# A graph layer on one core: SyncE's first loads ahead of the scales, a ring of 33 places, ten tiles by single rows, 40 tiles gathered by TensorE

### What does this kernel compute?

```python
h = relu(layernorm(x))                              # x: 6250 nodes x 96
node = bn(relu(h @ W_node + b_node))                # bn: mean and variance over all rows
edge = bn(relu(edge_attr @ W_edge + b_edge))        # 100,000 edges, 4 attributes each
message = concat([h[src], h[dst], edge], axis=1)    # 288 columns
message = bn(relu(message @ W_msg + b_msg))
out = x + segment_sum(message, dst, 6250) + node    # the edges come sorted by dst; src is random
```

### Which lines change?

GpSimd's tiles: `NEAR` grows from nine groups (36 tiles) to ten (40), spread over 123 groups from group 60 on. `FAR` is groups 188 and 190 and the first two tiles of group 192 (ten tiles, before eight); GpSimd gathers the other two tiles of group 192. Of the 128 partitions ScalarE loads the single rows of 70 (before 88) and SyncE those of 58 (before 40), SyncE two a group from the first group on. The part of the ring that is used again has 33 places (before 31), and the buffer of TensorE's gathered rows moves out of the ring, into the edge statistics. SyncE no longer waits for `main_ready` ahead of the loop's loads. VectorE makes `dst_at` ahead of the edge statistics' sum, and waits for the zeroed `agg` behind the constants and not ahead of them.

```diff
-LATE = 31
+LATE = 33
-FAR = tuple(range(NG - BODY - 2, NG - BODY))
-FAR_T = len(FAR) * TPG
-FAR_BY_ACT = 88
+FAR = (188, 190, 192)
+MIXED, MIXED_T = FAR[-1], 2
+FAR_T = (len(FAR) - 1) * TPG + MIXED_T
+FAR_END = FAR[0] - 2
+FAR_BY_ACT = 70
-NEAR_G = 9
+NEAR_G = 10
-NEAR_AT, NEAR_SPAN = 57, 126
+NEAR_AT, NEAR_SPAN = 60, 123
...
+        near = edge_st[:, :, :, :].rearrange("p k g s -> p (k g s)")[:, 0:NEAR_BUFS * TPG * C]
...
-            return [g for g in range(RAW, NG) if g not in NEAR + FAR]
+            return [g for g in range(RAW, NG) if g not in NEAR + FAR or g == MIXED]
...
-            sp.wait_ge(p1_lin, UNITS)
             sp.wait_ge(q_stored, 16 * NQ)
             sp.wait_ge(rel_stored, 16 * 6)
-            sp.wait_ge(main_ready, 1)
             sp.wait_ge(flag_ready, 1)
...
-                    for n in far_part(g, FAR_P1, (P - FAR_BY_ACT) * FAR_T, 0):
+                    for n in far_part(g, FAR_P1, (P - FAR_BY_ACT) * FAR_T, 2):
...
             dve.wait_ge(p1_stat, UNITS)
+            dve.wait_ge(p_kept, NQ + RAW)
+            dve.wait_ge(cols_in, 32)
+            V.tensor_tensor(dst_at[:, 0:NTILES].rearrange("p (g t) -> p g t", t=TPG),
+                            dst_c[:, :].rearrange("p (g t) -> p g t", t=TPG),
+                            base_c[:, :].unsqueeze(2).to_broadcast([P, NG, TPG]), ALU.subtract).then_inc(ramp_kept, 1)
             for k in range(3):
                 last = V.bn_aggr(four[:, k, :], edge_st[:, k, :, :].rearrange("c g s -> c (g s)"))
...
             V.memset(fold[:, :], 0.0)
-            dve.wait_ge(agg_zeroed, 32)
-            dve.wait_ge(rel_stored, 16 * 6)
             V.memset(hm[:, :, :, HW - 1:HW], 1.0)
-
-            dve.wait_ge(p_kept, NQ + RAW)
-            dve.wait_ge(cols_in, 32)
-            V.tensor_tensor(dst_at[:, 0:NTILES].rearrange("p (g t) -> p g t", t=TPG),
-                            dst_c[:, :].rearrange("p (g t) -> p g t", t=TPG),
-                            base_c[:, :].unsqueeze(2).to_broadcast([P, NG, TPG]), ALU.subtract).then_inc(ramp_kept, 1)
             dve.wait_ge(shift_made, 1)
...
+                dve.wait_ge(agg_zeroed, 32)
                 V.tensor_copy(window_ramp, ramp).then_inc(ramp_kept, 1)
```

More of the change, by code:

```diff
@@ L152, in graph_layer @@
         hots = late[:, 0:near_at].bitcast(bf16).rearrange("p (k b e) -> p k b e", k=HOT_BUFS, b=HOT_B)
-        near = late[:, near_at:near_at + NEAR_BUFS * TPG * C]
-        near_at += NEAR_BUFS * TPG * C
-        assert STAGES * PART_B * C <= near_at
         near_f = late[:, near_at:near_at + 2 * GROUP].rearrange("p (k e) -> p k e", k=2)
@@ L158, in graph_layer @@
         near_at += 2 * GROUP
+        assert STAGES * PART_B * C <= near_at
         assert near_at <= parts_at
@@ L167, in graph_layer @@
         xs = sb("xs", [P, 4, 2 * GROUP], bf16)
-        src_idx = sb("src_idx", [P, NTILES], i32)
+        src_idx = sb("src_idx", [P, NTILES + FAR_T], i32)
         bases = sb("bases", [1, NG + len(q_first_tiles())], i32)
@@ L202, in graph_layer @@
         ln_w = ln_buf[:, 1, :].rearrange("p (s b) -> p s b", s=6)
-        far = ln_buf[:, :, :].rearrange("p a f -> p (a f)")[:, 0:FAR_T * C]
+        far = ln_buf[:, :, :].rearrange("p a f -> p (a f)")[:, 0:len(FAR) * TPG * C]
         ident_b = sb("ident_b", [P, P], bf16)
@@ L222, in graph_layer @@
         flag = sb("flag", [1, 1], i32)
+        far_idx = src_idx[:, NTILES:NTILES + FAR_T]
         ln_rstd, ln_mean, ln_shift = ln_w[:, 3, :], ln_w[:, 4, :], ln_w[:, 5, :]
@@ L409, in far_before @@
         def far_before(g):
-            return sum(f <= g for f in NEAR + FAR)
+            return sum(f <= g for f in NEAR + FAR if f != MIXED)
         def slot(g):
@@ L421, in pool_groups, with by_gather, gathers_to @@
         def pool_groups():
-            return [g for g in range(RAW, NG) if g not in NEAR + FAR]
+            return [g for g in range(RAW, NG) if g not in NEAR + FAR or g == MIXED]
+        def by_gather(g):
+            return tiles(0, g) - (MIXED_T if g == MIXED else 0)
+        def gathers_to(m):
+            return sum(16 * by_gather(pool_groups()[n]) for n in range(m % 4, m + 1, 4))
         def part_blocks(c):
@@ L471, in due @@
             def due(h):
-                late = (rows - first - early * BACKLOG) * (h - BACKLOG) // (FAR[0] - BODY - BACKLOG)
+                late = (rows - first - early * BACKLOG) * (h - BACKLOG) // (FAR_END - BACKLOG)
                 return first + (early * h if h <= BACKLOG else early * BACKLOG + late)
-            return range(due(g), due(g + 1)) if g < FAR[0] - BODY else ()
+            return range(due(g), due(g + 1)) if g < FAR_END else ()
         def far_indices(engine, p):
-            at_tile = FAR[0] * TPG
             _, at_node = nc.values_load_multi_w_load_instructions(
-                src_idx[p:p + 1, at_tile:at_tile + FAR_T], [engine], min_val=0, max_val=N,
+                far_idx[p:p + 1, 0:FAR_T], [engine], min_val=0, max_val=N,
                 skip_runtime_bounds_check_because="a node of an edge, below N by the kind of input")
@@ L689, in _ @@
                             k = tile // TPG
-                            sp.wait_ge(pre_added, RING - LATE)
+                            sp.wait_ge(low_made, PARTS)
                             wait(sp, near_hot, (k - 1) * TPG * HOTS)
@@ L696, in _ @@
             with sp.Else():
+                sp.wait_ge(main_ready, 1)
                 for k in range(2):
@@ L720, in gather, with row_gather @@
                     tile = g * TPG + t
-                    row_gather(slot(g) * TPG + t, table, src_idx[:, tile:tile + 1], done)
-            def row_gather(tile, table, idx, done):
+                    if g != MIXED:
+                        row_gather(ring, slot(g) * TPG + t, table, src_idx[:, tile:tile + 1], done)
+                    elif t >= MIXED_T:
+                        row_gather(far, FAR.index(g) * TPG + t, table, src_idx[:, tile:tile + 1], done)
+            def row_gather(rows, at, table, idx, done):
                 nc.gpsimd.indirect_dma_start(
-                    out=ring[:, tile * C:(tile + 1) * C], out_offset=None, in_=table,
+                    out=rows[:, at * C:(at + 1) * C], out_offset=None, in_=table,
                     in_offset=bass.IndirectOffsetOnAxis(ap=idx, axis=0)).then_inc(done, 16)
@@ L746, in _ @@
                     if n >= 4:
-                        pool.wait_ge(gather_done[n % 4], 64 * (n // 4))
+                        pool.wait_ge(gather_done[n % 4], gathers_to(n - 4))
                     gather(g, p_table, gather_done[n % 4])
@@ L758, in _ @@
                     for t in range(TPG):
-                        row_gather(t, p_table, src_idx[:, t:t + 1], gen_rows)
-                        row_gather(TPG + t, q_table, gen_i[:, t:t + 1], gen_rows)
+                        row_gather(ring, t, p_table, src_idx[:, t:t + 1], gen_rows)
+                        row_gather(ring, TPG + t, q_table, gen_i[:, t:t + 1], gen_rows)
         @block.scalar
         def _(act):
-            act.dma_start(src_idx[:, RAW * TPG:NTILES], src_cols[:, RAW * TPG:NTILES]).then_inc(src_in, 16)
+            act.dma_start(src_idx[:, RAW * TPG:], src_cols[:, RAW * TPG:]).then_inc(src_in, 16)
             act.dma_start(pk[:, :], packed).then_inc(consts_in, 16)
@@ L1406, in add_gathered @@
                     dve.wait_ge(pre_summed, g + 1)
+                    if g >= RAW and (g not in NEAR + FAR or g == MIXED):
+                        m = g - RAW - far_before(g)
+                        dve.wait_ge(gather_done[m % 4], gathers_to(m))
                     if g in NEAR:
@@ L1411, in add_gathered @@
                     elif g in FAR:
-                        dve.wait_ge(far_in[g - FAR[0]], 16 * P * TPG)
-                        rows = far[:, (g - FAR[0]) * (TPG * C):(g - FAR[0] + 1) * (TPG * C)]
-                    else:
-                        if g >= RAW:
-                            m = g - RAW - far_before(g)
-                            dve.wait_ge(gather_done[m % 4], 64 * (m // 4) + 16 * tiles(0, g))
+                        k = FAR.index(g)
+                        dve.wait_ge(far_in[k], 16 * P * (MIXED_T if g == MIXED else TPG))
+                        rows = far[:, k * (TPG * C):(k + 1) * (TPG * C)]
+                    else:
                         rows = ring[:, slot(g) * (TPG * C):slot(g) * (TPG * C) + n]
@@ L1596 @@
         "x_t": x.T,
-        "src_cols": src_pad.reshape(IDX_W, TILE).T,
+        "src_cols": _np.concatenate([src_pad.reshape(NTILES, TILE), *(src_pad.reshape(NG, TPG, TILE)[g] for g in FAR)]).T[
+            :, 0:NTILES + FAR_T],
         "src_near": _np.stack([src[g * GROUP:(g + 1) * GROUP] for g in NEAR]),
```

### What does the profiler show before the change?

One profiled execution on the slowest core, in us unless ns is written; L12 is line 12 of the kernel. 1 busy time (PEld: TensorE's weight loads), 2 busy tenths in 40 slices (PEclk: granted clock), 3 DMA queues, 4 the chain that ended last, 5 costly groups with the idle time before them and its releaser, 6 DMA issues.

```text
span 953.0 us, 22364 instructions
## 1 busy us (share of the span) xinstructions
PE 812.3 (85%) x5759; PEld 635.9 (67%) x5759; DVE 723.4 (76%) x1718; ACT 353.2 (37%) x629; POOL 698.2 (73%) x742
## 2 busy tenths in 40 slices
PE   2744998985599988999999999998888798798777
PEld 1603673221499867888888888887676686577663
DVE  8576747999466788888898988887687686777435
ACT  3742468775255565222322322222222222222220
POOL 6777777777776777777777777777777777777770
PEclk9855577555699999999999999999999999999899
DMA  9576544446433543322223233333223323233223
GB/s 303 131 271 177 136 111 106 130 118 168 101 73 76 131 98 74 73 57 64 63 64 71 63 68 63 72 63 74 54 59 70 64 60 75 61 66 63 60 53 106
DMA packets 88328, 90.24 MB, mean 95 GB/s; under 512 B 56042, under 2 KB 65204, under 8 KB 88073
## 3 DMA queue, kind: packets, MB, share of 16 engines
q1 hardware_dynamic: 62449, 50.87, 19.2%
q0 software_dynamic: 23616, 36.32, 18.6%
q10 hardware_dynamic: 2136, 1.62, 0.6%
HBM read 70.86 MB, written 14.54 MB: 90 GB/s over the span
## 4 chain that ended last, share of the span: by engine, by line
PE 41%; POOL 22%; issue 15%; DVE 6%; DMA 6%; ACT 5%; SPq 3%; ACTq 1%; DVEq 1%; POOLq 0%
POOL ring L724 22%; PE pd L1091 9%; PE pb L1104 9%; PE pc L1074 8%; PE pc L958 4%; DMA ring<-p_table,src_idx 3%; PE pa L1054 2%; ACT r_sb L840 2%; PE pb L1002 2%; PE pa L1002 2%; DMA big_a<-zeros 2%; PE pd L1023 2%; ACT ring L784 1%; DVE edge_st L1305 1%; PE pd L952 1%
## 5 line engine op out<-in xcount | busy, mean ns | idle before, releaser
L724 POOL DMA_INDIRECT ring<-p_table,src_idx x690 | 652.5, 946 | 214.3 <-issue 200.0
L1091 PE MATMUL pd<-hm 128*97 128x129 f32 (+4 forms) x1564 | 323.1, 289 | 2.1 <-ACT hm L890 2.1
L1074 PE MATMUL pc<-w3q,r_sb 128*128 128x96 f32 x1564 | 285.3, 265 | 28.3 <-DVE hm L1395 14.1
L1074 PEld LDWEIGHTS pc<-w3q,r_sb 128*128 128x128 f32 x1564 | 251.4, 193 | 48.1 <-issue 38.4
L1104 PE MATMUL pb<-ring 128*128 128x288 bf16 x1764 | 238.9, 286 | 27.8 <-DVE ring L1473 16.8
L1473 DVE TENSOR_TENSOR ring<-ring,pb 128x896 bf16<-128x896 f32 x252 | 261.6, 1079 | 0.0
L880 ACT ACTIVATE r_sb<-pa 128x512 f32<-128x512 f32 x196 | 116.6, 595 | 379.4 <-PE pa L1054 246.3
L1104 PEld LDWEIGHTS pb<-ring 128*128 128x128 bf16 x1764 | 168.4, 98 | 90.4 <-DVE ring L1473 42.5
L1419 DVE TENSOR_TENSOR pc<-pc,ring 128x384 f32<-128x384 f32 x194 | 108.9, 562 | 134.8 <-DMA ring<-p_table,src_idx 77.3
L1091 PEld LDWEIGHTS pd<-hm 128*97 128x97 f32 x1564 | 198.6, 167 | 3.0 <-ACT hm L890 3.0
L890 ACT ACTIVATE hm<-pc 128x384 f32<-128x384 f32 x196 | 95.7, 488 | 83.6 <-DVE pc L1419 78.9
(11 more groups left out here) (146 smaller groups left out, 470.6 us busy)
## 6 DMA issues: line engine op xcount, KB each, us to landing
ln_buf<-p_table ACTq DMA_DIRECT2D x704, 0.4 KB
ring<-p_table,src_idx POOLq DMA_INDIRECT x690
hm<-x_stack SPq DMA_DIRECT2D x94, 90.0 KB
xs<-x_stack SPq DMA_DIRECT2D x98, 72.0 KB
w3q<-q_table SPq DMA_DIRECT2D x394, 11.2 KB
x_stack<-ring SPq DMA_DIRECT2D x6, 980.0 KB, 5.7
ln_buf<-p_table SPq DMA_DIRECT2D x320, 0.4 KB
ring<-in_x_nodes SPq DMA_DIRECT2D x5, 480.0 KB, 9.2
```

The source lines that it names most:

```text
L724: nc.gpsimd.indirect_dma_start(out=ring[:, tile * C:(tile + 1) * C], out_offset=None, in_=table, in_offset=bass.IndirectOffsetOnAxis(ap=id ...
L1074: last = nc.tensor.matmul(pc[:, j % 2, t * C:(t + 1) * C], r_sb[:, j % 2, t * TILE:(t + 1) * TILE], w3q[:, j, t * q_per_group(g) // TPG, : ...
L1091: last = nc.tensor.matmul(pd[0:M1, j % 2, WIN - window(g):HW], hm[:, j, t, WIN:HW], hm[:, j, t, WIN - window(g):HW], start=(t == 0), stop= ...
```

### What were the times without the change?

| | before |
|---|---|
| median of the runs | 954.26 us |
| the profiled execution, its own time | 954.81 us |
| its span | 953.0 us |
| TensorE busy (matmul) | 812.3 us, 85% |
| VectorE busy | 723.4 us, 76% |
| GpSimd busy | 698.2 us, 73% |
| ScalarE busy | 353.2 us, 37% |
| GpSimd idle before its gathers of p, no releaser shown | 200.0 us |
| chain that ended last, by engine | PE 41%, POOL 22%, issue 15%, DVE 6%, DMA 6%, ACT 5% |

### What was predicted before the run?

The prediction took GpSimd's gathers to set the loop's end: 7.5 us for six gathers plus 3.9 us for the ring stall make 11.4 us, so 954.3 - 11.4 = 942.9 us, predicted as 943, between 939 and 951 us.

### What happened to the run time?

Change in run time: +1.3%.

The change makes the kernel slower: 966.61 us (963.7 to 968.56, four runs) against 953.0 us (the median of four runs of the kernel before; three of them gave the 954.26 us above), a ratio of 1.013 with a 95% interval of 1.0105 to 1.0156. The profiled execution took 963.7 us, its span is 961.9 us.

A forecast was written before the change was run, and what follows sets the result against it.

The forecast's parts named there:

- GpSimd's six gathers: GpSimd's gathers in the loop: 684 left of 690, at 1.25 us each, taking 7.5 us off the path.
- one stall at the ring: GpSimd's one long wait for a place of the ring, 308.85 instead of 304.9 us: all 3.9 us should go.
- The earlier start: Ahead of the loop: TensorE starts some 4 us earlier, which counts only through GpSimd's stall at the ring.
- 260 more single-row loads on SyncE, two a group from the start, could slow the early groups a little: Early loop groups: a counter-effect of the added row loads on SyncE, given no size in us.
- TensorE would catch up near group 150: With about 0.25 us more per group, the loop catches up with GpSimd near group 150, not 125, before the end.
- The four tiles: Four more tiles of 49 matmuls on TensorE: 26.5 us more there, and as much more one-hot building on VectorE.
- the slack: VectorE's waits for gathered rows from about 607 us on, 77.3 us in all, with GpSimd setting the loop's end.
- TensorE, or SyncE in front of it, never catches up: Slower case: 26.5 us of matmuls come onto the path against 11.4 saved, about 969 us; slower by over 0.5%: 0.07.

### Why was the prediction wrong?

**GpSimd's six gathers were right, and half of its stall.** The forecast took six gathers (7.5 us) and one stall at the ring (3.9 us) off a chain that GpSimd sets, 943 us in all. With the change GpSimd starts its last gather at 920.3 us instead of 929.6, 9.3 of the 11.4 us; the stall only halved, from 4.16 to 2.16 us, as the early groups came late: with SyncE's early row loads left out, GpSimd waited at most 0.3 us for a place. With all of SyncE's single-row loads in the loop left out, the last gather started at 918.3 us and the time was 943.4 us, the number forecast.

**The earlier start was right and worth nothing here.** The forecast let TensorE start the loop some 4 us earlier. Its first product starts 6.5 us earlier. VectorE came to the end of the statistics 2.7 us sooner, at 229.3 instead of 232.0 us; this point differs between the profiled executions of all the kernels here, 226.5 to 233.2 us, so only about 3.8 us are the change's. The early groups then lost it again.

**The step that failed: "260 more single-row loads on SyncE, two a group from the start, could slow the early groups a little", and with it that TensorE would catch up near group 150.** This term stood without a duration, and it is the main cause of the slower kernel: the row loads fill SyncE's queue. The loads of q, which every group's products need, go through the same queue in order. One row takes 0.41 us of it from start to start and the reading of ten node numbers 1.26 us, so with the numbers' share a row costs over half a microsecond. Early, a pair of groups took SyncE 4.8 us on average from 242 to 300 us; TensorE starts a group's edge products every 1.89 us in the kernel before, 3.8 us a pair.

Late, four loads of q (1.9 us) and three to four rows a group held TensorE back again: ten groups from 850 to 900 us, 13 when those rows were left out. TensorE never caught up, VectorE's 77.3 us of waits for gathered rows in the kernel before went to nothing, and the loop ended after GpSimd.

Taking all 495 rows out of the loop made the change's 966.6 us 943.4, 23.2 us less (22 by the ratios to the kernel before); only the 220 early ones, 952.3 us; only the 275 late ones, 948.3 us. The parts do not add up, as GpSimd's end is the floor at 943. These runs leave out all rows of a stretch, the 235 that the kernel before also loaded in its loop among them; the 260 added ones alone were not tried.

The Trainium skill, "DMA: Bandwidth & Descriptors", section "Issuing engines are not separate DMA queues", says that issuing from several engines saves only sequencer time, which it calls usually small relative to the DMA itself. Here that time is what counts: the chain of waits from 790 us to the end, with the early rows left out, has 23.3% of its stretch on SyncE's issues of q and 12.9% on those of the rows. The Trainium skill, "Perfetto Trace Analysis", section "What 'DMA-bound' means", has as one thing that can bind a kernel the DMA sequencer, its track solid with DMA slices. SyncE's timeline with the change agrees: from 242 to 300 us no gap in it is longer than 1.12 us.

**The four tiles were sized well, but the slack was promised twice.** The forecast priced them at 26.5 us of TensorE's time; the row of these matmuls grew by 23.2 us. That did fit into the 77.3 us of waits: without SyncE's rows the kernel with 40 tiles took 943.4 us and still had 36.8 us of waits left. With nine groups on TensorE, and the rows as in the change, it took 953.8 us, GpSimd at the end again. So with the rest of the change in place neither the tiles nor the rows alone put TensorE on the path; together they did. The forecast's way to a slower kernel was that "TensorE, or SyncE in front of it, never catches up", at 969 us and with a chance of 7%; that is what happened, at 966.6. But its sum, the tiles' 26.5 us less the saving, holds nothing for SyncE's queue, and the same 40 tiles cost nothing once the rows were out of that queue. That the two numbers lie so close is luck.

**The rows alone cost time too.** In the kernel before, with only the single rows moved to SyncE, the time was 962.9 us, 1.1% longer. There they reach the end by another way: the early groups come late, and GpSimd, which still sets the end, stalls 11.30 us for a place of the ring instead of 4.16.

### What carries over to other kernels?

A DMA queue that carries loads in order for the pacing engine is an engine with a budget of its own: price each load that is added by the start-to-start time in the trace, with the register reads ahead of it, and compare the sum per group with the pace of every stretch that it runs beside. Slack that is read as a total of waits is one account for all parts of a change; what each part draws from it has to be added before it is called free. Late groups cost nothing at first where another engine sets the end, as GpSimd did here; they cost when that engine has gone once round the ring and waits for a place that a late group still holds, or when too little time is left to catch up.

### What did the runs show of the hardware?

Loading single rows from SyncE is dear by issue, not by bytes: a row of 0.4 KB holds the queue 0.41 us from start to start (0.23 us of it shown as the load), an edge block of 72 KB is shown with 0.31 to 0.38 us where it stands alone, and reading ten numbers into registers takes another 1.26 us. TensorE's clock fell behind a wait: after an idle of 3.79 us from 870.5 us on, two window products took 0.59 us in the chain instead of 0.30, and the granted clock of 868 to 879 us was 0.72, which is a mean over full speed (2.4 GHz) and half (1.2 GHz).
